# Two token groups of the shared expert computed in fp32 at the end of the attention stage, six left in the last stage

### Which function is being tuned?

```python
x = x + L1_conv(layernorm_c(x))             # convolution, two attentions, gates
h = layernorm_t(tokens(x))
out = x + routed(h)                         # two of eight experts for each token
        + relu(h @ ws1.T) ** 2 @ ws2.T      # shared: 256 -> 512 -> 256, every token
```

### What was edited?

Pairs 5 and 6 are no longer stored to `ht_dram`. Their shared expert is computed from `xT` in plain fp32 (one product in the place of three, unsplit weights loaded at iteration 8) inside the attention's iterations 10, 11 and 12, and added to `x_res` there. The shared stage keeps groups 0, 1, 2, 3, 4 and 7 as they were. All 32 tiles are still gathered in it, in the group order 0, 5, 1, 2, 6, 3, 4, 7, and the tiles of groups 5 and 6 are stored as soon as their routed rows are added.

```diff
+GROUP = 4
+EARLY = (5, 6)
 ...
 def shared(ws1, ws2):
-            GROUPS = TILES // GROUP
+            GROUPS = TILES // GROUP - len(EARLY)
+            LATE = [g for g in range(TILES // GROUP) if g not in EARLY]
+            SEQUENCE = [g * GROUP + t for g in (0, 5, 1, 2, 6, 3, 4, 7) for t in range(GROUP)]
 ...
                 def _(pool):
-                    for t in range(TILES):
+                    for n, t in enumerate(SEQUENCE):
                         for k in range(2):
-                            u = t * 2 + k
+                            u = n * 2 + k
 ...
                 def _(pe):
                     for c in range(LEAD):
                         project(c)
-                    for t in range(TILES):
+                    for t in range(GROUPS * GROUP):
                         project_back(t)
                         project(t + LEAD)
 ...
                 def _(dve):
-                    for t in range(TILES):
-                        add_routed(t + 1)
-                        add_y(t)
-                        c = t + LEAD
+                    late = 0
+                    for n, t in enumerate(SEQUENCE):
+                        add_routed(n + 1)
+                        if t // GROUP in EARLY:
+                            continue
+                        add_y(late)
+                        c = late + LEAD
                         low_a(c)
 ...
 def attention(on):
 ...  # SyncE
+                    if i == PAIRS:
+                        sp.wait_ge(s["conv"], PAIRS)
+                        sp.dma_start(plain1[:, :], A["L1_ffn_ws1"]).then_inc(s["s_weights"], 16)
+                        sp.dma_start(plain2[:, :], A["L1_ffn_ws2"]).then_inc(s["s_weights"], 16)
 ...
-                    if has(i - 5):
+                    if has(i - 5) and i - 5 not in EARLY:
 ...  # TensorE
+                def shared_up(p, k):
+                    if p not in EARLY:
+                        return
+                    c = EARLY.index(p) * KI + k
+                    bank = (bankF, bankS["down"])[k % 2]
 ...
+                    for kc in range(KC):
+                        last = nc.tensor.matmul(bank[:, :], plain1[:, kc * IS + k * P:kc * IS + (k + 1) * P], xT[:, kc * 512:(kc + 1) * 512],
+                                                start=(kc == 0), stop=(kc == KC - 1))
+                    last.then_inc(s["s_up"], 1)
+                def shared_down(p, t):
 ...
+                    bank = (bankC, bankQ)[t // 2]
+                    pe.wait_ge(s["s_square"], (n + 1) * KI)
 ...
+                    for k in range(KI):
+                        last = nc.tensor.matmul(bank[:, t % 2 * C:(t % 2 + 1) * C], shared_a[k][:, t * P:(t + 1) * P], plain2[:, k * C:(k + 1) * C],
+                                                start=(k == 0), stop=(k == KI - 1))
+                    if t % 2:
+                        last.then_inc(s["s_down"], 1)
 ...  # in TensorE's loop over i
                     turn_rows(i - 5, 0)
+                    shared_down(i - 6, 0)
 ...
                     turn_rows(i - 5, 1)
+                    shared_down(i - 6, 1)
 ...
+                    shared_down(i - 6, 2)
 ...
+                    shared_down(i - 6, 3)
 ...
                     branch(i)
+                    shared_up(i - 5, 0)
 ...
                     turn_logits(i - 5)
+                    shared_up(i - 5, 1)
 ...
+                    shared_up(i - 5, 2)
 ...
                     attend_along(i - 2)
+                    shared_up(i - 5, 3)
 ...  # ScalarE
                     if p:
                         act.wait_ge(s["f_logits"], p)
-                        act.wait_ge(s_turned_out, p * 16)
+                        if p - 1 in EARLY:
+                            act.wait_ge(s["s_up"], (EARLY.index(p - 1) + 1) * KI)
+                        else:
+                            act.wait_ge(s_turned_out, sum(g not in EARLY for g in range(p)) * 16)
 ...
+                def activate_shared(p, k):
 ...
+                    nc.scalar.activation(shared_a[k][:, :], bank[:, :], ACT.Relu).then_inc(s["s_relu"], 1)
+                    act.wait_ge(s["s_relu"], c + 1)
+                    nc.scalar.activation(shared_a[k][:, :], shared_a[k][:, :], ACT.Square).then_inc(s["s_square"], 1)
 ...  # VectorE
+                def add_shared(p, half):
+                    if p not in EARLY:
+                        return
+                    dve.wait_ge(s["s_down"], EARLY.index(p) * 2 + half + 1)
+                    x2 = x_tile(p * PT + half * 2, n=2)
+                    nc.vector.tensor_tensor(x2, x2, (bankC, bankQ)[half][:, :], ALU.add).then_inc(s["s_added"], 1)
```

More of the change, by code:

```diff
@@ L806, in shared @@
         def shared(ws1, ws2):
-            GROUP = 4
-            GROUPS = TILES // GROUP
+            GROUPS = TILES // GROUP - len(EARLY)
             KI = IS // P
@@ L813, in shared, with token_tile @@
             N = GROUP * P
+            LATE = [g for g in range(TILES // GROUP) if g not in EARLY]
+            SEQUENCE = [g * GROUP + t for g in (0, 5, 1, 2, 6, 3, 4, 7) for t in range(GROUP)]
+            PLACE = {t: n for n, t in enumerate(SEQUENCE)}
+            def token_tile(m):
+                return LATE[m // GROUP] * GROUP + m % GROUP
             with ExitStack() as on:
@@ L844, in load @@
                             sp.wait_ge(s["h_low"], g - RING + 1)
-                        sp.dma_start(hT_raw[g % RING][:, :], ht_dram[:, g * KC * N:(g + 1) * KC * N]).then_inc(s_raw[g % RING], 16)
+                        sp.dma_start(hT_raw[g % RING][:, :], ht_dram[:, LATE[g] * KC * N:(LATE[g] + 1) * KC * N]).then_inc(s_raw[g % RING], 16)
                     for g in range(2 * RING):
                         load(g)
[L848 to L852, removed]
+                    late = 0
+                    for n, t in enumerate(SEQUENCE):
+                        if t // GROUP in EARLY:
+                            sp.wait_ge(s["sum"], n * 2 + 2)
+                        else:
+                            if late % GROUP == 0:
+                                load(late // GROUP + 2 * RING)
+                            late = late + 1
+                            sp.wait_ge(s["added"], late)
+                        sp.dma_start(out[t * P:(t + 1) * P, :], x_tile(t)).then_inc(s["stored"], 16)
                     sp.wait_ge(s["stored"], TILES * 16)
@@ L933, in low_a, with add_routed @@
                         low_half(nc.vector, aT[g % RING][1][:, part], a[k][:, :], aT[g % RING][0][:, part]).then_inc(s["a_low"], 1)
-                    def add_routed(t):
-                        if t >= TILES:
+                    def add_routed(n):
+                        if n >= TILES:
                             return
+                        t = SEQUENCE[n]
                         for k in range(2):
-                            u = t * 2 + k
+                            u = n * 2 + k
                             dve.wait_ge(s_routed[u % DEPTH], (u // DEPTH + 1) * 16)
@@ L944, in add_routed, with add_y @@
                                                            in1=x_tile(t), op0=ALU.mult, op1=ALU.add).then_inc(s["sum"], 1)
[L946 to L949, removed]
+                    def add_y(m):
+                        t = token_tile(m)
+                        dve.wait_ge(s["down"], m + 1)
+                        dve.wait_ge(s["sum"], PLACE[t] * 2 + 2)
+                        nc.vector.tensor_tensor(x_tile(t), x_tile(t), bankY[m % GROUP][:, 0:C], ALU.add).then_inc(s["added"], 1)
                     low_h(0)
@@ L983, in attention @@
             s_turned_out = sem("moe1_turned_out")
+            s.update({f"s_{n}": sem(f"shared_early_{n}") for n in ("weights", "up", "relu", "square", "down", "added")})
             for ax in AXES:
@@ L997, in attention @@
                 held.extend(halves_of(name, width))
+            plain1, plain2 = (sb(f"attn_{name}", [P, width], on=on, side="right") for name, width in (("ws1", KC * IS), ("ws2", IS // P * C)))
+            KI = IS // P
             step = 512
@@ L1024, in attention @@
             val2 = sb("attn_val2", [P, 512], on=on)
+            shared_a = [val, expo["down"], expo["along"], att_down]
             feat2 = sb("attn_feat2", [F, 512], on=on)
@@ L1125, in _ @@
                     sp.wait_ge(s_stored[b], IMAGES // RING * 16)
-                sp.wait_ge(s_turned_out, PAIRS * 16)
+                sp.wait_ge(s_turned_out, (PAIRS - len(EARLY)) * 16)
             @block.gpsimd
@@ L1315, in turn_logits @@
                     last.then_inc(s["f_turned_back"], 1)
+                def shared_up(p, k):
[3 more added lines that the diff above has]
+                    bank = (bankF, bankS["down"])[k % 2]
+                    pe.wait_ge(s["s_weights"], 2 * 16)
+                    pe.wait_ge(s["f_copied"], p * 2 + 2)
+                    if c >= 2:
+                        pe.wait_ge(s["s_relu"], c - 1)
+                    else:
+                        pe.wait_ge(s[("along_sb", "att_sb")[k]], PAIRS)
```

(29 more changed lines are left out.)

### What does the profiler show before the change?

One profiled execution on the slowest core, in us unless ns is written; L12 is line 12 of the kernel. 1 busy time (PEld: TensorE's weight loads), 2 busy tenths in 40 slices (PEclk: granted clock), 3 DMA queues, 4 the chain that ended last, 5 costly groups with the idle time before them and its releaser, 6 DMA issues. The chain is left out here.

```text
span 1185.8 us, 19867 instructions
## 1 busy us (share of the span) xinstructions
PE 1020.3 (86%) x5710; PEld 862.3 (73%) x5710; DVE 615.7 (52%) x1713; ACT 521.0 (44%) x1320; POOL 264.8 (22%) x274
## 2 busy tenths in 40 slices
PE   6956669999999999992589999998856899988897
PEld 6955658888888888881356666666525899986786
DVE  5488662333333333326446677556777455545575
ACT  6027354444444444432143344433225566656563
POOL 0000012111111111106632200000000444424574
PEclk9999999999999999995789999997665899998898
DMA  9533501111111111217222201002320344435453
GB/s 359 234 107 140 180 23 49 52 52 54 54 54 54 54 53 52 52 35 254 91 94 80 87 4 54 36 18 72 114 100 8 109 140 138 136 106 160 142 153 115
DMA packets 63091, 114.69 MB, mean 97 GB/s; under 512 B 9682, under 2 KB 43108, under 8 KB 62116
## 3 DMA queue, kind: packets, MB, share of 16 engines
q1 hardware_dynamic: 49764, 77.72, 18.6%
q0 software_dynamic: 12960, 35.41, 10.3%
q10 hardware_dynamic: 288, 0.47, 0.1%
HBM read 73.96 MB, written 39.59 MB: 96 GB/s over the span
## 5 line engine op out<-in xcount | busy, mean ns | idle before, releaser
L574 POOL DMA_INDIRECT experts_rows_sb<-h_rows,ids_i x142 | 134.3, 946 | 745.0 <-POOLq L402 415.2
L761 DVE TENSOR_TENSOR experts_a_sb<-experts_a_sb,experts_bankU 128x512 f32<-128x512 f32 x71 | 48.9, 689 | 224.8 <-PE experts_bankU L180 224.8
L714 ACT ACTIVATE experts_a_sb<-experts_bankG 128x512 f32<-128x512 f32 (+1 forms) x142 | 69.7, 491 | 93.1 <-PE experts_bankG L180 91.8
L705 ACT ACTIVATE experts_hT<-experts_bankH 128x256 fp32r<-128x256 f32 x142 | 54.2, 382 | 91.2 <-PE experts_bankH L634 91.1
L727 ACT ACTIVATE experts_y_sb<-experts_bankY 128x256 f32<-128x256 f32 x142 | 54.6, 384 | 86.9 <-PE experts_bankY L177 67.2
L1135 POOL DMA_INDIRECT attn_y<-y_rows,pos_i x64 | 64.2, 1003 | 106.2 <-DVE x_res L1549 51.8
L178 PE MATMUL attn_bankC<-attn_padded,attn_w_high 128*128 128x512 f32 x144 | 68.5, 476 | 20.8 <-ACT attn_feat L1421 15.7
L834 POOL DMA_INDIRECT shared_y<-y_rows,pos_i x64 | 66.1, 1033 | 62.6 <-DVE x_res L943 32.3
L177 PE MATMUL experts_bankY<-down_plain,experts_aT_plain 128*128 x284 | 73.0, 378 | 0.0
L183 DVE TENSOR_TENSOR experts_aT<-experts_bankA,experts_aT 128x256 fp32r<-128x256 f32 x142 | 59.6, 420 | 23.9 <-ACT experts_aT L722 23.9
L641 PE MATMUL experts_bankA<-konst_sb,experts_a_sb 128*128 128x128 f32 x426 | 70.3, 274 | 0.4 <-DVE experts_aT L183 0.4
(11 more groups left out here) (365 smaller groups left out, 2821.3 us busy)
## 6 DMA issues: line engine op xcount, KB each, us to landing
y_rows<-experts_y_sb SPq DMA_DIRECT2D x142, 128.0 KB
h_rows<-xn SPq DMA_DIRECT2D x32, 256.0 KB, 2.3
x_res<-in_x SPq DMA_DIRECT2D x4, 1024.0 KB, 12.0
mix_xT<-in_xt SPq DMA_DIRECT2D x4, 1024.0 KB, 13.9
gate_raw<-in_L_ffn_gate_w SPq DMA_DIRECT2D x1, 4096.0 KB, 14.2
up_raw<-in_L_ffn_up_w SPq DMA_DIRECT2D x1, 4096.0 KB, 23.6
x_rows<-x_res SPq DMA_DIRECT2D x16, 256.0 KB
x_res<-x_rows SPq DMA_DIRECT2D x8, 512.0 KB, 3.5
```

The lines of the kernel that those rows point to most:

```text
L574: nc.gpsimd.indirect_dma_start(rows[t % DEPTH][:, :], None, h_dram, bass.IndirectOffsetOnAxis(ap=ids_i[:, t:t + 1], axis=0)).then_inc(s_ro ...
L714: nc.scalar.activation(a_sb[i % RING][:, :], bankG[i % RING][:, 0:hidden], ACT.Silu if gate is not None else ACT.Relu).then_inc(s["act"], 1)
L761: nc.vector.tensor_tensor(a_sb[i % RING][:, :], a_sb[i % RING][:, :], bankU[i % RING][:, 0:hidden], ALU.mult).then_inc(s["a"], 1)
```

### How long did it take before?

| | value |
|---|---|
| median of 3 runs | 1187.8 us (1187.14 to 1193.16) |
| profiled execution, its own time | 1187.6 us |
| its span | 1185.8 us |
| TensorE matmul busy in the span | 1020.3 us (86%) |
| ScalarE, VectorE, GpSimd busy | 521.0, 615.7, 264.8 us |
| 742.5 to 771.5 (an iteration in mid-pipeline): TensorE busy, granted clock | 28.21 of 29.00 us, 1.00 |
| 860 to 870 (drain): TensorE busy, granted clock | 7.32 of 10.00 us, 0.67 |
| 870 to 880 (drain): TensorE busy, granted clock | 8.54 of 10.00 us, 0.50 |
| 1080 to 1100 (shared stage): TensorE, VectorE, ScalarE busy | 18.88, 12.72, 14.49 of 20.00 us |

### What happened to the run time?

New time over old: 1.0114, so slower.

The kernel after takes 1202.05 us (median of 10 runs, 1198.13 to 1206.16), against 1187.64 us before in the same session (10 runs, 1185.42 to 1193.16): 1.0114 times, 95% interval 1.0095 to 1.0132, 14.4 us slower.

A forecast was written before the change was run, and what follows sets the result against it. TensorE was taken to bound both the attention's drain and the shared stage. From 1187.8 us, 26 us more in the drain and 20 us less in the stage gave 1194 us, range 1179 to 1216.

The forecast's parts named there:

- 26 us more in the attention's drain: Attention's drain: from 857 on, 51 us against 25 before, so it grows by 26 us and later stages start later.
- 20 us less in the shared stage: Shared stage: eight tiles fewer at 2.82 us take away 22.6 us, put at 20 us less after VectorE's hold-ups.
- The sign: Whole kernel: slower by over 0.5% at chance 0.52, within 0.5% at 0.26, faster by over 0.5% at 0.22.
- Not all of that comes back: all 64 gathers stay.: Shared stage: the 22.6 us taken away return only in part, since 48 gathers less 8 want 51 us, TensorE's tiles 45.
- 1.27 us each: Shared stage: one gather takes 0.95 us plus an issue gap of 0.32 us.
- a few us: Shared stage: VectorE, taking the tiles in the new order, holds TensorE up for some microseconds.
- The number of units and their times: Attention's drain: two pairs are 64 units of 256 columns, 57 us at 1.2 GHz, about 29 us at 2.4 GHz.
- 8 us at 1.2 GHz and some return to it: Attention's drain: the clock rises some 8 us into the added work, with some return to the low clock later.
- only bounded by 12 us: Shared stage before: matmuls went from 0.43 to 0.23 us within 12 us of dense work, used to time the drain's clock.
- the strong case on the other side: Drain and shared stage: clock up from the first added matmul, gathers never bind; drain grows by 17 us, total 1181 us.
- its 24 us for the stage: Shared stage, in the 1181 us case: the stage gives 24 us because the gathers never bind.

### Why was the prediction wrong?

The forecast was 1194 us: 26 us more in the attention's drain and 20 us less in the shared stage. The measured time is 1202.05 us, against 1187.64 us before. The sign was right. Both terms were off by more than the sum was: the stage gave 17 us less than forecast and the drain cost 9 us less. That the total came within 8 us is luck.

**Main cause.** The shared stage gave back almost nothing, because the 64 indirect gathers that it kept cost more in it than before. With the added work of the drain left out, the kernel took 1184.94 us, 2.6 us under the kernel before. The stage's work on TensorE did shrink as forecast: with the gathers replaced by plain loads of the same size, the stage took 75.7 us with six groups and 97.4 us with eight, 21.7 us apart. With the gathers in place it took 111.0 and 113.7 us. Put as times of the whole kernel, the gathers cost 18.0 us before (1187.5 to 1169.5) and 34.4 us after (1202.05 to 1167.65); the 16.4 us between them are the gain that was lost.

**The step that failed: "Not all of that comes back: all 64 gathers stay."** I priced the gathers by their rate alone, 1.27 us each, with VectorE passing the delay on to TensorE, which gave a few us. The rate was right (0.95 us and a gap of 0.33 us), and that delay occurred (TensorE waited 6.2 us for VectorE in the stage, 1.5 us with plain loads). What I missed is that the other engines stall in a long run of gathers, with no wait to account for it. TensorE idled between the matmuls of one product, 0.3 to 1.8 us at a time, from 1124.9 to 1142.4, until 2.6 us after the run had ended, and its clock fell to 0.51. ScalarE stood still for 13.7 us until 1139.61, and again for 16.0 us. TensorE's matmuls waited 15.4 us under the name issue in the stage, 7.5 us before. With plain loads the stage's same matmuls were busy for 71.1 us in place of 85.9, and TensorE was idle for 4.6 us in place of 25.1; none of the idle time was called issue. That held for loads issued by SyncE (1167.65 us) and by GpSimd (1168.53 us). The chain of waits of the kernel before showed such gaps already:

```profile
1099.80 1.02 issue
1100.83 0.48 PE shared_bankU L178
1101.31 1.64 issue
```

I passed over them.

Why the same 64 gathers cost more after: they come in longer runs. A gather waits only until VectorE has added the rows that lie in its buffer. The tiles of groups 5 and 6 are added without a product of TensorE, so eight buffers come free without waiting for TensorE. The longest run has 12 gathers before and, twice, 20 after, and GpSimd had to wait for VectorE 21 times before and 10 times after. The two long episodes of after lie in the two runs of 20, while a run of 10 saw 1.1 us of gaps. That the length of the runs is the reason is argued from this, and from the episodes that end 1.2 to 2.6 us behind a run. A kernel in which each tile's gathers also waited for TensorE to finish the tile two places before still had runs of 18 and took 1200.13 us, so it isn't shown.

**The drain, 26 us forecast, 17.1 measured.** The number of units and their times held: 64 of 256 columns at 0.43 to 0.48 us, 28 us of matmuls at full clock. The mis-sized term is the clock: I gave it 8 us at 1.2 GHz and some return to it. It was at 2.4 GHz from the first added matmul, the granted clock of the drain was 0.90 in place of 0.59, and the old matmuls there took half their time (0.46 us in place of 0.90). Two rows of the kernel before would have said so: a routing matmul in the same place took 0.67 us where the one 3.5 us earlier had taken 1.02, and the shared stage's matmuls went from 0.63 to 0.39 us 4.0 us after its first one, which I had only bounded by 12 us. The 17 us are what I had named as the strong case on the other side; its 24 us for the stage had no source, as its eight tiles come to 22.6. The Trainium skill, page "TensorE: Matmul & The Clock Gate", Part 1, states that the clock has two levels, 1.2 and 2.4 GHz, and follows how busy TensorE has been; the trace agrees (0.90 us and 0.43 us a unit).

**What the clock could not be blamed for.** In the shared stage it fell after TensorE had begun to idle, not ahead of it: the first gaps stand at 1124.9 with matmuls still at full rate before them.

**Open.** What is late. Idle time between matmuls without a wait could point to the stream of instructions. The Trainium skill, page "Runtime: NRT & Kernel Launch", section "Instruction fetch mechanics", states that an engine's sequencer refills its instructions in blocks of 16 KiB through a DMA queue of its own. The profile agrees on the size (queue q8, kind instruction: 54 packets, 0.88 MB, 16 KB each). If such a block were what the engines wait for, its landing should end a stall. None does: in the views of the DMA queues of after from 1120 to 1144 and from 1178 to 1193, which hold both long episodes, no queue of the kind instruction moved a packet. The first episode begins at the same place in the program in both kernels, 16.5 and 16.3 us behind the first multiplication back; the run of gathers begins at the same distance too, 5.2 us behind it, so the place does not tell the two apart. Nor was it parted whether the indirect operation, its scattered rows or its density is to blame.

### What carries over to other kernels?

Work taken off the bounding engine comes back only if the rest of the stage can run at the new pace: ask what becomes denser, and what now comes free in a burst. Idle time without a releaser inside an unbroken sequence of matmuls is a finding, and should be laid beside the timelines of the engines that issue transfers. A stage with many indirect gathers is priced by replacing them once with plain loads of the same size; here that was worth 18 us in the kernel before, more than the change gave with the gathers away (1.9 us). Work moved into a stage where TensorE runs at the low clock can cost less than its rows there say, since it also lifts the clock of what is there.

### What did the runs show of the hardware?

- Indirect gathers issued back to back by GpSimd (0.95 us each, 0.30 us apart) went with stalls of TensorE (0.3 to 1.8 us a gap) and ScalarE (up to 16.0 us) that have no known releaser; plain loads by GpSimd (0.54 us each) and by SyncE, same bytes, did not, at up to 264 GB/s.
- TensorE's stalls ended 1.2 to 2.6 us after a run of gathers, in the kernel before (run to 1104.4, stall to about 1106) as in the kernel after (1139.8, 1142.4).
- No packet of an instruction queue moved during the two long stalls of the kernel after.
- The granted clock of the drain rose from 0.59 to 0.90 by 28 us of dense fp32 matmuls, which lengthened it by 17 to 18 us only; the rest came back from the old matmuls there.
- A plain fp32 matmul of 256 columns took 0.43 us at full clock and 0.90 us at the low one.
